# Attention and routed experts in one kernel: the chain's transposes in 32-column pieces, paired divisions, and the experts' places on GpSimd

**Profile.** The page is one execution under the profiler, slowest core; times in us unless marked ns, Lnnn a source line. Parts: engine busy times, 40 slices in busy tenths (PEclk is TensorE's granted clock), DMA queues, the critical chain, the costliest instruction groups (busy, mean ns, idle before and its releaser), DMA issues.

```text
span 1156.2 us, 30616 instructions
## 1 busy us (share of the span) xinstructions
PE 1094.6 (95%) x12514; PEld 581.9 (50%) x12514; DVE 817.8 (71%) x1611; ACT 706.7 (61%) x928; POOL 533.1 (46%) x637
## 2 busy tenths in 40 slices
PE   3898899989999999999999999999999999999997
PEld 2434233333443458899988974434344343443432
DVE  7887999989999952222222239899998999999920
ACT  2534566656677654444444456677766776667686
POOL 2332887785778400000000008567676765764523
PEclk9899899989999999999999999999999999999998
DMA  5786336536375767778888752736537365364110
GB/s 169 239 288 233 100 97 207 171 108 199 79 231 158 211 191 224 234 234 234 229 229 234 232 156 72 205 82 208 169 94 219 108 189 159 101 197 96 42 34 20
DMA packets 134832, 193.14 MB, mean 167 GB/s; under 512 B 13718, under 2 KB 107766, under 8 KB 134646
## 3 DMA queue, kind: packets, MB, share of 16 engines
q1 hardware_dynamic: 125990, 173.35, 50.5%
q0 software_dynamic: 8704, 17.84, 5.3%
HBM read 118.69 MB, written 72.35 MB: 165 GB/s over the span
## 4 chain that ended last, share of the span: by engine, by line
PE 83%; DVE 12%; ACT 2%; DMA 1%; issue 1%; SPq 1%; ACTq 0%
PE psS L881 17%; PE psV L918 17%; PE psM L881 14%; PE psS L992 11%; DVE mx L1162 7%; PE psS L1005 5%; PE psS L981 5%; PE psX L881 5%; DVE xn L1154 2%; PE psX L950 2%; PE psX L958 1%; PE psS L973 1%; ACT probs L852 1%; DVE stats L1135 1%; PE psV L1034 1%
## 5 line engine op out<-in xcount | busy, mean ns | idle before, releaser
L852 ACT ACTIVATE probs<-psS 128x1024 f32<-128x1024 f32 x512 | 503.4, 1022 | 217.2 <-PE psS L881 215.9
L1162 DVE TENSOR_REDUCE mx<-psM 128x1 f32<-128x512 f32 x758 | 493.8, 684 | 38.9 <-PE psM L881 31.6
L881 PE MATMUL psS<-qstack,kstack 75*32 75x512 bf16 x4096 | 312.8, 382 | 2.0 <-ACT probs L852 1.7
L881 PE MATMUL psM<-kstack,qstack 72*32 72x512 bf16 x3032 | 282.6, 385 | 26.6 <-DVE mx L1162 21.3
L656 POOL DMA_INDIRECT w_e<-slot_outs,slots x128 | 121.9, 953 | 364.2 <-ACT probs L852 335.9
L918 PE MATMUL psV<-probs,v_s 128*32 128x512 f32 x2048 | 266.6, 596 | 0.6 <-ACT probs L852 0.6
L1162 DVE TENSOR_REDUCE mx<-psX 128x1 f32<-128x512 f32 x266 | 182.0, 684 | 16.6 <-PE psX L881 13.4
L881 PEld LDWEIGHTS psM<-kstack,qstack 72*32 72x32 bf16 x3032 | 80.7, 95 | 213.5 <-DVE mx L1162 135.5
L881 PEld LDWEIGHTS psS<-qstack,kstack 75*32 75x32 bf16 x4096 | 101.9, 97 | 107.7 <-ACT probs L852 14.6
L992 PE MATMUL psS<-h,w_e 128*128 128x256 f32 x576 | 148.1, 380 | 0.6 <-ACT h L787 0.6
L1216 DVE TENSOR_TENSOR ys<-psS,w_e 128x256 f32<-128x256 f32 x72 | 30.6, 425 | 159.5 <-PE psS L1005 159.5
(11 more groups left out here) (176 smaller groups left out, 804.0 us busy)
## 6 DMA issues: line engine op xcount, KB each, us to landing
w_e<-in_wall SPq DMA_DIRECT2D x72, 578.0 KB, 4.1
stack_rows<-parts SPq DMA_DIRECT2D x90, 384.0 KB
qstack<-stack_rows SPq DMA_DIRECT2D x64, 288.0 KB
kstack<-stack_rows SPq DMA_DIRECT2D x64, 288.0 KB
xs<-slot_rows SPq DMA_DIRECT2D x72, 128.0 KB, 3.9
slot_outs<-ys SPq DMA_DIRECT2D x72, 128.0 KB, 4.0
qk_f<-qk_rows SPq DMA_DIRECT2D x13, 512.0 KB
xn<-in_x SPq DMA_DIRECT2D x8, 512.0 KB, 5.8
```

The lines of the kernel that those rows point to most:

```text
L852: act.activation(probs[:, u % CH, 2 * half:2 * half + 2, :], psS[:, 2 * half:2 * half + 2, :], ACT.Exp, scale=SCALE).then_inc(s_exp, 1)
L881: mm = pe.matmul(dst[32 * n:32 * (n + 1), :], lhsT[:, 32 * n:32 * (n + 1)], rhs, start=True, stop=True, tile_position=(0, 32 * n))
L1162: dve.reduce_max(mx[:, i % CH, col:col + 1], max_banks[max_bank(g, i)], AX.X).then_inc(s_mx, 1)
```

**Old kernel.**

| what | before |
|---|---|
| median of three runs | 1160.52 us (1157.43 to 1161.83) |
| profiled execution | 1158.09 us |
| its span | 1156.2 us |
| TensorE (PE) busy | 1094.6 us, 95% |
| VectorE (DVE) busy | 817.8 us, 71% |
| ScalarE (ACT) busy | 706.7 us, 61% |
| GpSimd (POOL) busy | 533.1 us, 46% |
| chain that ended last | PE 83%, DVE 12%, ACT 2% |

**Computes.**

```python
xn = layernorm(x)                                  # x: 16 x 512 x 128
# attention, 16 heads of 8 features
q, k, v = split(xn @ Wqkv.T + bqkv)
attn = softmax(einsum('bhqd,bhkd->bhqk', q, k) / scale)
out = einsum('bhqk,bhkd->bhqd', attn, v) @ Wo.T + bo
# experts: 8 of them, 128 -> 256 -> 256 -> 128, the best two for each token
gate = softmax(xn @ gate_w + gate_b);  vals, idx = top_k(gate, 2)
h = gelu(xn @ w1 + b1);  h = gelu(h @ w2 + b2);  e = h @ w3 + b3
y = sum over the two of vals * e[idx]
return x + out + y
```

**Change tried.**

- The transposes `out0` to `out3`, `att_turn` and the projection `wo` are made as matmuls of 32 columns of weights each (`quarters`), and the turn of the maxima as two such matmuls with fp32 results, for which `mparts` is padded to 64 columns.
- VectorE divides two chunks of the output with one reciprocal and one multiply.
- The experts' bases, the spare slots and the expert of each tile are computed on GpSimd in batch 0 (`place`), behind its scan; VectorE only makes tile counts from the row counts. `place_experts`, `find_spares` and `find_experts` leave VectorE.
- The ranks' matmuls stand right behind the first `max_turn`, not behind the projection of v 14; the projection of batch 5 stands ahead of the first maxima; six routing steps stand among the first maxima instead of five.
- The expert block stands behind batch 6 instead of 5; scatters, spares and gathers are paced anew; the maxima of the next batch are spread anew over the units.

```diff
-MOE0, MOE1, PER = 5, 6, 72
+MOE0, MOE1, PER = 6, 7, 72
...
-        mparts = sb("mparts", [P, CH, SPLITS * HEADS], BF16)
+        mparts = sb("mparts", [P, CH, 2 * 32], BF16)
...
-        psMT = psX[:, 0:256].bitcast(BF16)
+        psMT = psX[:, :]
...
-            quads_of("turn", 8, 12)
+            quads_of("turn", 8, 12) + project(5)
...
-        BESIDE_MAX = BESIDE_MAX + sum([project(g) for g in range(5, 13)], [])
+        BESIDE_MAX = BESIDE_MAX + sum([project(g) for g in range(6, 13)], [])
...
-        ROUTED = (4, 9, 10, 12, 14)
-        RANKED_BEHIND = ("v", 14)
-        ACT_ROUTING = (RUN_UP.index(("v", 7)), RUN_UP.index(RANKED_BEHIND))
+        ROUTED = (4, 6, 8, 10, 12, 14)
+        ACT_ROUTING = (RUN_UP.index(("v", 6)), len(AHEAD_OF_MAX + BESIDE_MAX) - 1)
...
-        STEADY = (4, 3, 3, 4, 3, 5, 4, 5, 4, 5, 4, 4)
-        NEXT = (2, 5, 5, 4)
+        STEADY = (4, 3, 3, 5, 4, 5, 4, 4, 4, 4, 4, 4)
+        NEXT = (2, 4, 5, 5)
...
-            if g >= 2 and i < NEXT[0]:
-                return i % 2
+            if g >= 2 and i < QUAD:
+                return 1 - i % 2
...
-        PACE = 9
+        PACE = 8
...
-            return 2 + 70 * t // TILES
+            return 8 + 76 * t // TILES
...
-            return 72 + k // 2
+            return 84 + k // 2
...
+            def place():
+
+                in_tile, total, tmp = wide[0], wide[1], wide[1]
                 pool.wait_ge(s_ranked, 3)
...
+                pool.tensor_scalar(count, a[:, (TILES - 1) * NE:], 1.0, 0.0, ALU.mult, ALU.add).then_inc(s_count, 1)
                 link(pool.tensor_tensor(rank, a, total, ALU.subtract))
                 link(pool.tensor_tensor(rank, rank, in_tile, ALU.add))
-                pool.wait_ge(s_base, 1)
+
+                tiles = sums[:, 0, 0:NE]
+                pool.wait_ge(s_tiles, 1)
...
+                    link(pool.tensor_tensor(sums[:, :, r + n:r + NE], sums[:, :, p + n:p + NE],
+                                            sums[:, :, p:p + NE - n], ALU.add))
...
+                for e in range(NE):
+                    mark = spare_marks[:, e * SPARE:(e + 1) * SPARE]
+                    link(pool.tensor_scalar(mark, j, first_spare[:, e:e + 1], count[:, e:e + 1], ALU.is_ge, ALU.mult))
+                    link(pool.tensor_tensor(at, at if e else j, mark, ALU.add))
...
+                for e in range(NE - 1):
+                    dst = marks[:, n:2 * n] if e else marks[:, 0:n]
+                    link(pool.tensor_scalar(dst, iota_s[:, :], end[:, e:e + 1], 1.0, ALU.is_ge, ALU.mult))
...
                         place_v(b + 1)
+                        if b == 0:
+                            place()
...
-                        mm = pe.transpose(psMT[0:SPLITS * HEADS, c * P:(c + 1) * P], mparts[:, c, :], ident_b[:, :])
+                        for n in range(2):
+                            mm = pe.matmul(psMT[32 * n:32 * (n + 1), c * P:(c + 1) * P],
+                                           mparts[:, c, 32 * n:32 * (n + 1)], ident_b[:, :], start=True, stop=True,
+                                           tile_position=(0, 32 * n))
...
-                        mm = pe.transpose(dst[:, q * P:(q + 1) * P], ot[:, q, c * P:(c + 1) * P], ident_s[:, :])
+                        mm = quarters(dst[:, q * P:(q + 1) * P], ot[:, q, c * P:(c + 1) * P], ident_s[:, :])
...
-                    turn_rows(out_bank(b), att, s_att)
+                    for c in range(CH):
+                        mm = quarters(out_bank(b)[:, c * P:(c + 1) * P], att[:, c, :], ident_s[:, :])
+                    mm.then_inc(s_att, 1)
...
-                        mm = pe.matmul(out_bank(b)[:, c * P:(c + 1) * P], attT[:, c * P:(c + 1) * P], wo_s[:, :],
-                                       start=True, stop=True)
+                        mm = quarters(out_bank(b)[:, c * P:(c + 1) * P], attT[:, c * P:(c + 1) * P], wo_s[:, :])
...
             step("max_turn", None, -1, 1)
+
+            pe.wait_ge(s_cst, 1)
+            pe.wait_ge(s_pick, 1)
+            pe.wait_ge(s_lread, NB // 4)
+            for i, m in enumerate((tri_b, ones_b)):
+                mm = pe.matmul(psS[:, i, :], m, pair_b, start=True, stop=True)
+            mm.then_inc(s_rank, 1)
             for kind, g in BEHIND_MAX:
                 run_up(kind, g)
-                if (kind, g) == RANKED_BEHIND:
...
+                    if has_next(b):
+                        if c % 2 == 0:
+                            return
+                        src = psX[:, :].rearrange("p (c h e) -> p c h e", c=2, e=SECOND)
+                        first = c - 1
...
+                    dve.reciprocal(rden[:, first:c + 1, :], src[:, :, :, HD]).then_inc(s_rd, n)
...
+                    dve.tensor_tensor(att[:, first:c + 1, :].rearrange("p c (h e) -> p c h e", e=HD),
+                                      src[:, :, :, 0:HD],
+                                      rden[:, first:c + 1, :, None].to_broadcast([P, n, HEADS, HD]),
+                                      ALU.mult).then_inc(s_norm, n)
...
-            def place_experts():
-
-                dve.wait_ge(s_ranked, 2)
...
+            def count_tiles():
+
+                dve.wait_ge(s_count, 1)
                 ints = sums[:, 0, 4 * NE:5 * NE].bitcast(I32)
                 link(dve.tensor_scalar(ints, count, float(SLOT - 1), None, ALU.add))
                 link(dve.tensor_single_scalar(ints, ints, SLOT.bit_length() - 1, ALU.logical_shift_right))
-                link(dve.tensor_copy(tiles, ints))
...
+                dve.tensor_copy(sums[:, 0, 0:NE], ints).then_inc(s_tiles, 1)
...
             step("max_turn", None, -1, 1)
-            route(len(ROUTED))
-            place_experts()
...
-                    if (b, u) == (1, 6):
-                        find_spares()
-                    if (b, u) == (2, 6):
-                        find_experts()
+                    if (b, u) == (0, 3):
+                        count_tiles()
```

More of the change, by code:

```diff
@@ L120, in build_block_kernel @@
         picks, rank = wide[4:6], wide[6]
+        count = xT[1][:, 3 * NE + SPARE:4 * NE + SPARE]
         sums = xT[0][:, 0:10 * NE].rearrange("p (k m) -> p k m", k=2)
@@ L164, in build_block_kernel @@
         s_etile = sem("s_etile")
-        s_base = sem("s_base")
+        s_count, s_tiles = sem("s_count"), sem("s_tiles")
         s_pick, s_rank, s_ranked, s_slots = sem("s_pick"), sem("s_rank"), sem("s_ranked"), sem("s_slots")
@@ L453, in _ @@
             park_v(5)
-            write_rows(2, 1, 0, first_parts[2])
             rows_written(sp, 1)
@@ L466, in _ @@
                 park_v(g)
+            write_rows(2, 1, 0, first_parts[2])
             write_max(0, 0)
@@ L598, in route @@
                 pool.tensor_tensor(pair_b, picks[0], picks[1], ALU.add).then_inc(s_pick, 1)
-                in_tile, total = wide[0:2]
+            def place():
+                in_tile, total, tmp = wide[0], wide[1], wide[1]
                 pool.wait_ge(s_ranked, 3)
@@ L606, in route @@
                     a, b_, n = b_, a, 2 * n
+                pool.tensor_scalar(count, a[:, (TILES - 1) * NE:], 1.0, 0.0, ALU.mult, ALU.add).then_inc(s_count, 1)
                 link(pool.tensor_tensor(rank, a, total, ALU.subtract))
                 link(pool.tensor_tensor(rank, rank, in_tile, ALU.add))
-                pool.wait_ge(s_base, 1)
+                tiles = sums[:, 0, 0:NE]
+                pool.wait_ge(s_tiles, 1)
+                pool.wait_ge(s_count, 1)
+                link(pool.tensor_scalar(sums[:, 0, NE:2 * NE], tiles, 1.0, 0.0, ALU.mult, ALU.add))
+                link(pool.tensor_scalar(sums[:, 1, NE:2 * NE], count, 1.0, 0.0, ALU.mult, ALU.add))
+                p, r, n = NE, 2 * NE, 1
+                while n < NE:
+                    link(pool.tensor_scalar(sums[:, :, r:r + n], sums[:, :, p:p + n], 1.0, 0.0, ALU.mult, ALU.add))
+                    link(pool.tensor_tensor(sums[:, :, r + n:r + NE], sums[:, :, p + n:p + NE],
+                                            sums[:, :, p:p + NE - n], ALU.add))
+                    p, r, n = r, (r % (3 * NE)) + NE, 2 * n
+                link(pool.tensor_scalar(end, sums[:, 0, p:p + NE], 1.0, 0.0, ALU.mult, ALU.add))
+                link(pool.tensor_tensor(base, end, tiles, ALU.subtract))
+                link(pool.tensor_scalar(base, base, float(SLOT), 0.0, ALU.mult, ALU.add))
                 link(pool.tensor_tensor(v3(rank), v3(rank), per_e(base), ALU.add))
@@ L613, in route @@
                     over_experts(col[4 + k], v3(tmp))
[L614 to L617, removed]
+                    link(pool.tensor_scalar(slots[:, k, :], col[4 + k], 1.0, 0.0, ALU.mult, ALU.add))
+                link(pool.tensor_tensor(first_spare, sums[:, 1, p:p + NE], count, ALU.subtract))
+                link(pool.tensor_tensor(first_spare, base, first_spare, ALU.subtract))
+                j, at = spare_j[:, 0:SPARE], xT[1][:, 3 * NE:3 * NE + SPARE]
+                for e in range(NE):
+                    mark = spare_marks[:, e * SPARE:(e + 1) * SPARE]
```

(48 more changed lines are left out.)

**After the run.** The kernel now needs 0.8% more time.

| what | before | after |
|---|---|---|
| median of four runs | 1159.84 us (1157.43 to 1161.83) | 1169.39 us (1167.09 to 1171.52) |
| ratio of after to before | | 1.008 (95% interval 1.0055 to 1.0104) |
| profiled execution, its span | 1158.09, 1156.2 us | 1167.09, 1165.3 us |

The account below looks back on a forecast made before the run. TensorE and VectorE were taken to bound the kernel together; 5 us from the start, 2 from the searches and 4 from VectorE's saving made 11 us less, 1149.5 us, with 8 chances in 10 between 1137 and 1163.

Parts of the forecast that it names:

- The price of a unit of pieces: Chain in later batches: a unit of 32 instructions of 128 columns takes 0.86 us, as the weighted sum's 8 of 512.
- the rival by which the pieces would be too short to hide their weight loads: Chain units: 1.3 us instead of 0.86, each batch 1.5 us longer, ending near 1176 us; slower by over 0.5%: 0.14.
- TensorE even: Chain in each later batch: three units at +0.15 us and one at -0.35, so no change in TensorE's time.
- counting half of VectorE's saving: Later batches: VectorE does 0.5 us less per batch; half counted, 0.25 us x 15, about 4 us gained.
- booked as a small cost of VectorE: Later batches: VectorE copies an fp32 instead of a bf16 transpose, counted within its net 0.5 us less per batch.
- The start: Batches 0 and 1: 7.5 us of placing leaves VectorE; 1 and 1.5 us given back, net 5 us gained.
- The searches: Batches 1 and 2: the spares' and experts' searches leave VectorE, an estimated gain of 2 us.

**Why the prediction was wrong.**

Forecast were 1149.5 us, with 1137 to 1163 as the range and 0.14 for slower; measured were 1169.39, 9.5 us more than before.

**The main cause is the new chain.** Put alone into the kernel before, the 32-column pieces, the fp32 turn of the maxima and the paired divisions made it 1172.38 us against 1159.91 (ratio 1.0102, 1.0047 to 1.0156). All the rest of the change, with the old chain and the old spread of the maxima, took 1160.81 us (1.0008, 0.9981 to 1.0036); with the new chain beside it and the same spread it took 1169.09, 8.3 us more. The pieces for the output's turns and projection bear the larger part: alone they took 1168.45 us against 1160.46 (1.0071, 1.0043 to 1.0099). The turn of the maxima alone took 1164.16 us (1.0039, 1.0015 to 1.0063).

**The price of a unit of pieces was nearly right.** 0.86 us was forecast from the weighted sum, and 0.88 measured; the rival by which the pieces would be too short to hide their weight loads, at 1.3 us, did not come, though the time moved its way.

**The step that failed: "TensorE even".** The chain turns and projects the output of the batch before, in four units of each batch. The forecast had three of these units 0.15 us longer and one 0.35 us shorter, which is +0.10 us a batch, and rounded it away. With the pieces alone three units grew by 0.16, 0.19 and 0.30 us and one fell by 0.31, +0.34 in sum, and TensorE's busy time in a steady batch rose from 46.26 to 46.58 us. Some 0.2 us of this is TensorE's own work: the 0.10 rounded away, and four times the 0.02 by which a unit costs more than forecast. The other 0.13 is a wait for VectorE's reduction in the third unit, which the forecast did not have. An fp32 turn of 128 columns had been one instruction on the full width; four of them took 0.59 us. In pieces they are 32 instructions, 0.88 us, since each is now a matmul in two passes. The 0.12 us saved behind a unit do not make that good; only the projection, which had two passes before as well, gains. The Trainium skill, page "TensorEngine Tiling (Array Packing)", section "Gotcha 2: Feature Incompatibilities", lists the transpose mode for fp32 inputs among what column tiling excludes. By that rule a turn in pieces pays a matmul's price, and the rows agree, with 0.88 us for 0.59.

**The second failed step: counting half of VectorE's saving.** 0.25 us a batch, 4 us in all, were booked because VectorE looked as full as TensorE. The saving was smaller than that: a reciprocal over two chunks took 358 ns where one over a single chunk took 248, so its cost is not nearly all fixed, and with the whole new chain VectorE's busy time in a steady batch fell only from 43.55 to 43.49 us. And it bought nothing against the kernel before, whose batch of 47.30 us grew to 47.68. What the paired divisions did was to take away the 0.13 us of waiting that the pieces had brought into the third unit (3.67 us with the pieces alone, 3.56 with the paired divisions as well, 3.38 before). The lengths of the other chain units followed TensorE's work. Short waits for a bank within a batch do not make the engine behind them a second limit: the batch has to be read unit by unit.

**The turn of the maxima was booked as a small cost of VectorE, and it stands on the path.** Its fp32 result makes the copy 0.67 us instead of 0.42, and it is the copy that frees the bank for TensorE's next tile: alone it made a steady batch 0.17 us longer, though TensorE's own work fell by 0.21.

**The start: 5 us forecast as gain, 4.8 us measured as loss, by the middle of batch 0.** The 7.5 us of placing did leave VectorE, and the first maxima were ready 4.9 us earlier. But their write stood in the DMA queue behind row writes that wait for GpSimd's split, which now came behind the routing. TensorE stood for 7.2 us and then ran at 1.2 GHz (granted clock 0.50) to about 134 us. Before the change it had stood 4.8 us here, behind the placing, and run at that clock to about 129 us: one wait was exchanged for a longer one. The reordering of the queue and of GpSimd is part of the change, though not of the printed lines of the diff, and the forecast took no account of it. With the maxima's write put first the changed kernel took 1165.09 us, some 4 us less; the first exponential came 6.7 us earlier, and TensorE stood 6.3 us for GpSimd's counts instead.

**The searches: 2 us forecast, 5.4 measured.** From the middle of batch 0 to that of batch 3 the time fell from 151.19 to 145.84 us, nearly all of it between the middles of batches 1 and 2 (52.97 and 47.80 us). The chain of waits of the kernel before shows what went; VectorE's search of the experts made TensorE stand for 2.8 us, and the scores behind it took 0.85 us instead of 0.43:

```profile
244.48 0.83 DVE stats L1294
...
248.03 1.21 DVE mx L1162 x2
...
249.90 0.85 PE psS L881 x6
```

The timeline has TensorE's wait in brackets:

```profile
248.68 1.22 PE L881 MATMUL psM<-kstack,qstack 72*32 72x512 bf16 x8 [2.84 <-DVE mx L1162]
```

The granted clock from 252 to 256 us was 0.54. So this stall cost its own length and the slow stretch behind it. This gain and the loss at the start cancel: at batch 3 the changed kernel was 0.6 us ahead, and with the old chain it was 5.8 us behind in the middle of batch 0 and 0.3 us ahead at batch 3. That all but the chain netted nothing is thus a loss and a gain that offset each other, neither of them as forecast.

**What stays open.** 15 batches at 0.38 us make 5.7 of the 12.5 us that the new chain cost by itself. The last chain adds nothing: its turns and divisions took 0.66 us longer, but its projection took 1.08 us instead of 2.07, at a granted clock of 1.00 where it had been 0.50, and the stretch from the middle of batch 15 to the end took 25.13 us instead of 25.41. In the trace of the new chain alone the remainder lies between the middles of batches 0 and 5 (256.4 us, against 245.8 before, where five times 0.38 would make 1.9) and between those of batches 12 and 13 (49.19, against 47.30). In three of these six batches a small instruction of VectorE was held up by nearly 2 us (below). Held-up instructions of this kind of over 1.7 us stand three times in that trace, three times in that with the turn of the maxima alone, twice in each of those with the pieces alone, with the old spread, and with the old chain beside the rest of the change, once in the changed kernel, and not in the kernel before; the batches that hold them took 1.2 to 3.8 us more than a steady batch of the same kernel (one that also has VectorE's search in it is left out). With one trace of each kernel, whether the new chain makes them more frequent was not settled. Nor was the stretch around the expert block, from the middle of batch 5 to that of batch 7: 365.1 us before, 369.4 after, 366.6 with the old chain.

**What to carry to other kernels.**

Before cutting a full-width transpose into column pieces, count instructions times passes: here a one-pass fp32 turn that became a two-pass matmul cost more (0.88 us for 0.59) than the switch between forms saved (0.12), while a matmul that already had two passes gained (0.88 us for 1.09). Take a saving on a second engine into the sum only where a unit of the batch ends on that engine's work. And when work moves to another engine, follow every queue behind it to the next stage's first instruction: one write that waits in order for a late engine took back a start that was 5 us earlier.

**What the runs showed of the hardware that was not expected.**

A VectorE instruction on 64 elements, which takes 0.23 us, took 1.99 us beside GpSimd. In the timeline of the kernel before with the new chain alone:

```profile
364.50 0.96 POOL L632 DMA_INDIRECT slot_rows<-h,spare  x1 [0.30 <-issue]
...
364.89 1.99 DVE L1174 SCALAR_TENSOR_TENSOR mr<-mx,mparts 128x64 f32<-128x64 f32 x1
365.48 1.30 POOL L683 TENSOR_TENSOR xres<-xres,bo_s 128x512 f32<-128x512 f32 x1
```

It began beside one GpSimd instruction and ended with the next, at 366.88 us against 366.78. TensorE waited for the maxima: that unit took 5.14 us against 3.21 in a steady batch, the next one 4.16 against 2.93 at a granted clock of about 0.8, and the batch 51.45 us against 47.68. The changed kernel has the same on a cast with one input: 1.95 us for 0.21, begun at 311.54 us within an indirect transfer's issue and ended at 313.49, with the addition behind it (312.15 to 313.42). The Trainium skill, page "SBUF — State Buffer", section "Who interferes with whom", says that a VectorE instruction with two SBUF inputs contends with a GpSimd instruction that reads SBUF. The row above agrees, with 1.99 us for 0.23. It does not explain the length: the VectorE instruction had begun 0.59 us before the addition, beside the issue of an indirect transfer alone, and why it was held through both is not shown; the cast has one input only.

Leaving the full-width form has a price of its own in the rows: the first scores behind a full-width unit took 0.55 us instead of 0.43 before the change, and 0.43 behind a unit of pieces.
